# Flamingo gated cross-attention and feed-forward layer on one core: three PSUM banks in turn for the projections and the turning of x, which moves between the halves of v

## What was changed

The two projection banks and the bank for x become three banks used in turn, in the order of the list `uses`; a user waits for the reader of the use three before it. x of row b+2 is turned in slots 6 and 8 instead of 12 and 14, and rounded and split in slots 7 and 9. GpSimd normalises x of b+2 between the two halves of k's rope, and adds the residual after q's rope. VectorE's statistics move to row b+3. The loads of x and of ctx go one row further ahead and stand elsewhere in the order of the DMA issues: x ahead of q's first half, ctx last in the loop, directly ahead of the next row's stacking of k. The loop body, begun two rows ahead of the first, takes the place of the hand-written start.

```diff
-        proj_ps = [pb(f"proj_ps{t}") for t in range(TT)]
-        tr_ps = pb("tr_ps")
+        proj_ps = [pb(f"proj_ps{n}") for n in range(3)]
...
+
+        uses = [("q", 1, 0), ("q", 1, 1), ("v", 1, 0), ("x", 2, 0), ("v", 1, 1), ("x", 2, 1),
+                ("o", -1, 0), ("o", -1, 1), ("k", 2, 0), ("k", 2, 1)]
+        place = {(what, half): (n, ahead) for n, (what, ahead, half) in enumerate(uses)}
+
+        def use_of(what, b, half):
+            n, ahead = place[what, half]
+            return len(uses) * (b.row - ahead + 2) + n
+
+        def bank_of(what, b, half):
+            return proj_ps[use_of(what, b, half) % len(proj_ps)]
+
+        def former_use(what, b, half):
+
+            use = use_of(what, b, half) - len(proj_ps)
+            while use >= 0:
+                what, ahead, half = uses[use % len(uses)]
+                former = Batch(use // len(uses) - 2 + ahead)
+                if former.exists:
+                    return what, former, half
+                use -= len(proj_ps)
+            return None
...
             def body(b):
                 stack_half("k", b, 1)
                 stack_half("q", b, 1)
-                load_x(b + 2)
-                load_ctx(b + 2)
                 load_residual(b)
                 stack_half("k", b + 1, 0)
+                load_x(b + 3)
                 stack_half("q", b + 1, 0)
                 load_mask(b + 2)
                 store_x2(b + -1)
+                load_ctx(b + 3)
 
             load_weight(0)
+            load_ctx(Batch(0))
+            load_x(Batch(0))
             load_weight(1)
-            load_x(Batch(0))
-            load_ctx(Batch(0))
-            load_mask(Batch(0))
             load_weight(2)
             load_weight(3)
+            body(Batch(-2))
             body(Batch(-1))
             each_batch(body)
             body(Batch(B))
...
             def body(b):
                 rope("k", b + 1, 0)
+                normalise(b + 2, 0)
+                rope("k", b + 1, 1)
+                normalise(b + 2, 1)
                 split_out(b + -1, 2)
-                rope("k", b + 1, 1)
-                residual(b + -1)
                 rope("q", b + 1, 0)
                 split_out(b + -1, 3)
                 rope("q", b + 1, 1)
-                inverse_std(b + 2)
-                for t in range(TT):
-                    normalise(b + 2, t)
+                residual(b + -1)
                 split_ctx(b + 2)
-                for g in range(2):
-                    split_out(b, g)
-
-            first = Batch(0)
-            inverse_std(first)
-            split_ctx(first)
-            for t in range(TT):
-                normalise(first, t)
+                split_out(b, 0)
+                inverse_std(b + 3)
+                split_out(b, 1)
+
+            inverse_std(Batch(0))
+            body(Batch(-2))
...
-                    nc.scalar.activation(xnt_hi[:, 2 * u:2 * u + 2, :], tr_ps[:, :].rearrange("p (k s) -> p k s", k=2),
+                    nc.scalar.activation(xnt_hi[:, 2 * u:2 * u + 2, :], bank_of("x", b, u)[:, :].rearrange("p (k s) -> p k s", k=2),
...
                     exponentials(b, s)
                     if s in (6, 8):
                         copy_v(b + 1, (s - 6) // 2)
-                    if s in (13, 15):
-                        round_x(b + 2, (s - 13) // 2)
+                    if s in (7, 9):
+                        round_x(b + 2, (s - 7) // 2)
...
                         rope_sine("k", b + 1, 1)
-                    if s in (2, 4):
-                        rope_cos("q", b + 1, s // 2 - 1)
-                    if s in (3, 5):
-                        rope_sine("q", b + 1, s // 2 - 1)
-                    if s in (6, 7):
-                        statistics(b + 2, s - 6)
-                    if s == 6:
+                    if s == 3:
+                        rope_cos("q", b + 1, 0)
+                        rope_sine("q", b + 1, 0)
+                    if s == 4:
+                        rope_cos("q", b + 1, 1)
+                    if s == 5:
+                        rope_sine("q", b + 1, 1)
+                    if s == 7:
                         padding(b + 1)
+                    if s in (7, 9):
+                        split_x(b + 2, (s - 7) // 2)
                     if s == 8:
-                        variance(b + 2)
-                    if s == 9:
                         round_ctx(b + 2)
-                    if s in (10, 12):
-                        add_residual(b + -1, (s - 10) // 2)
                     if s == 11:
                         build_mask(b + 1)
+                    if s in (11, 12):
+                        add_residual(b + -1, s - 11)
+                    if s in (12, 13):
+                        statistics(b + 3, s - 12)
                     if s == 14:
+                        variance(b + 3)
+                    if s == 15:
                         rope_cos("k", b + 2, 0)
-                    if s in (13, 15):
-                        split_x(b + 2, (s - 13) // 2)
-                    if s == 15:
                         rope_sine("k", b + 2, 0)
...
-            round_ctx(first)
             split_weight(1)
-            for u in range(2):
-                split_x(first, u)
-            rope_cos("k", first, 0)
-            rope_sine("k", first, 0)
+            body(Batch(-2))
             split_weight(2)
             body(Batch(-1))
...
+            def wait_for_bank(what, b, half):
+
+                former = former_use(what, b, half)
+                if former is None:
+                    return
+                what, b, half = former
+                if what in "qk":
+                    pe.wait_ge(rope_read[what], b.count(2, half + 1))
+                elif what == "v":
+                    pe.wait_ge(v_copied, b.count(TT, half + 1))
+                elif what == "o":
+                    pe.wait_ge(x2_ready, b.count(TT, half + 1))
+                else:
+                    pe.wait_ge(x_split, b.count(2, half + 1))
...
                     if name == "k":
                         pe.wait_ge(weight_split, 1)
                         pe.wait_ge(ctx_split, b.count(1, 1))
-
-                        if (b + -3).exists:
-                            pe.wait_ge(x2_ready, (b + -3).count(TT, u + 1))
-                        else:
-                            pe.wait_ge(v_copied, (b + -1).count(TT, u + 1))
                     else:
                         pe.wait_ge(weight_split, 2)
                         pe.wait_ge(x_split, b.count(2, 2))
-
-                        pe.wait_ge(rope_read["k"], b.count(2, u + 1))
+                    wait_for_bank(name, b, u)
...
                     if name == "v":
                         pe.wait_ge(weight_split, 3)
                         pe.wait_ge(ctx_split, b.count(1, 1))
-
-                        pe.wait_ge(rope_read["q"], b.count(2, t + 1))
                     else:
                         pe.wait_ge(weight_split, 4)
                         pe.wait_ge(out_split, b.count(KT, KT))
-
-                        if (b + 2).exists:
-                            pe.wait_ge(v_copied, (b + 2).count(TT, t + 1))
-                        else:
-                            pe.wait_ge(x2_ready, (b + -1).count(TT, t + 1))
+                    wait_for_bank(name, b, t)
...
                 if not b.exists:
                     return
                 pe.wait_ge(xn_ready, b.count(TT, TT))
-
-                pe.wait_ge(x_split, b.count(2, u))
+                wait_for_bank("x", b, u)
...
-                    if s in (12, 14):
-                        transpose_x(b + 2, (s - 12) // 2)
+                    if s in (6, 8):
+                        transpose_x(b + 2, (s - 6) // 2)
...
-            for u in range(2):
-                transpose_x(Batch(0), u)
-            for u in range(2):
-                for tile in range(2):
-                    project_across("k", Batch(0), u, tile)
+            body(Batch(-2))
             body(Batch(-1))
...
```

More of the change, by code:

```diff
@@ L415, in copy_v @@
                     act.wait_ge(projected["v"], b.count(TT, t + 1))
-                    nc.scalar.activation(v_sb[:, b.c, t, :], proj_ps[t][:, :], ACT.Copy).then_inc(v_copied, 1)
+                    nc.scalar.activation(v_sb[:, b.c, t, :], bank_of("v", b, t)[:, :], ACT.Copy).then_inc(v_copied, 1)
             def copy_rcp(b, g):
@@ L453, in _ @@
             round_weight(1)
-            for u in range(2):
-                round_x(Batch(0), u)
+            body(Batch(-2))
             round_weight(2)
@@ L491, in split_x, with rope_product @@
                     dve.wait_ge(x_rounded, b.count(2, u + 1))
-                    nc.vector.tensor_tensor(xnt_lo[:, 2 * u:2 * u + 2, :], tr_ps[:, :].rearrange("p (k s) -> p k s", k=2),
+                    nc.vector.tensor_tensor(xnt_lo[:, 2 * u:2 * u + 2, :], bank_of("x", b, u)[:, :].rearrange("p (k s) -> p k s", k=2),
                                             xnt_hi[:, 2 * u:2 * u + 2, :].bitcast(F32), ALU.subtract).then_inc(x_split, 1)
```

(16 more changed lines are left out.)

## The program it belongs to

```python
def reference(x, ctx_1024, mask_BxS2_if1, g_xattn, g_ffn, Wq, Wk, Wv, Wo, bo, w_gate, w_up, w_down):
    # x, ctx_1024: (32, 256, 512) f32; 16 heads of 32; hidden 1536
    x = x + tanh(g_xattn[0]) * attn(layernorm(x), ctx_1024, ctx_1024, mask)
    x = x + tanh(g_ffn[0]) * ffn(layernorm(x))
    return x

def attn(Q, K, V, mask):
    q, k, v = heads(Q @ Wq.T), heads(K @ Wk.T), heads(V @ Wv.T)
    q, k = apply_rope(q), apply_rope(k)
    scores = einsum('bnhd,bmhd->bhnm', q, k) / sqrt(32)
    scores = where(mask != 0 and causal, scores, -inf)
    return einsum('bhnm,bmhd->bnhd', softmax(scores), v).reshape(b, s, d) @ Wo.T + bo

def ffn(x):
    return (silu(x @ wg.T) * (x @ wu.T)) @ wd.T
```

## The kernel as it stood

| | before |
|---|---|
| median of 3 runs | 2487.0 us |
| the profiled execution | 2485.15 us |
| its span in the profile | 2483.4 us |
| PE busy in the span | 2348.2 us, 95% |
| VectorE (DVE), ScalarE (ACT), GpSimd (POOL) busy | 1442.1, 1132.6, 874.9 us |
| PE busy in 300 to 1200 us (attention) | 861.22 of 900 us |
| DVE, ACT, POOL busy in 300 to 1200 us | 583.75, 570.65, 614.51 us |
| granted clock of TensorE in 300 to 1200 us | 1.00 |
| PE busy in 1400 to 2483 us (feed-forward) | 1078.45 of 1083 us |

### Profiler output for the unedited kernel

One profiled execution on the slowest core, in us unless ns is written; L12 is line 12 of the kernel. 1 busy time (PEld: TensorE's weight loads), 2 busy tenths in 40 slices (PEclk: granted clock), 3 DMA queues, 4 the chain that ended last, 5 costly groups with the idle time before them and its releaser, 6 DMA issues. The chain is left out here.

```text
span 2483.4 us, 51161 instructions
## 1 busy us (share of the span) xinstructions
PE 2348.2 (95%) x17786; PEld 2105.8 (85%) x17786; DVE 1442.1 (58%) x4769; ACT 1132.6 (46%) x3691; POOL 874.9 (35%) x838
## 2 busy tenths in 40 slices
PE   3999999999999999999987899999999999999999
PEld 3788888888888888888866899999999999999998
DVE  3666666666666666666646555555555555555554
ACT  1566666666666666666665322222222222222222
POOL 5667676676766766767620000000000000000000
PEclk9999999999999999999988999999999999999999
DMA  5877777777787776777744100000000000000000
GB/s 148 136 133 146 147 128 147 133 146 146 128 148 133 146 149 127 145 135 146 131 77 163 35 35 35 28 25 35 35 35 18 35 35 35 26 27 35 35 35 18
DMA packets 97410, 223.51 MB, mean 90 GB/s; under 512 B 16512, under 2 KB 21120, under 8 KB 96640
## 3 DMA queue, kind: packets, MB, share of 16 engines
q1 hardware_dynamic: 97152, 220.20, 43.2%
HBM read 85.92 MB, written 33.55 MB: 48 GB/s over the span
## 5 line engine op out<-in xcount | busy, mean ns | idle before, releaser
L1125 PE MATMUL gu_ps<-ffn_xt_hi,ffn_hi 128*128 128x256 f32 x3072 | 499.9, 284 | 8.5 <-issue 5.2
L941 ACT ACTIVATE th<-gu_ps 128x256 f32<-128x256 f32 x384 | 147.6, 384 | 765.7 <-PE gu_ps L1125 765.7
L1125 PE MATMUL gu_ps<-ffn_xt_lo,ffn_hi 128*128 128x256 f32 x3072 | 492.9, 283 | 0.0
L386 ACT ACTIVATE prob<-prob,neg_max 128x128 f32<-128x128 f32 (+1 forms) x1024 | 455.8, 449 | 63.4 <-DVE neg_max L543 57.2
L1125 PEld LDWEIGHTS gu_ps<-ffn_xt_hi,ffn_hi 128*128 128x128 f32 x3072 | 444.1, 190 | 39.3 <-issue 9.6
L1035 DVE SCALAR_TENSOR_TENSOR silu<-th,gu_ps 128x256 f32<-128x256 f32 x384 | 161.8, 421 | 492.6 <-ACT th L941 492.6
L1125 PEld LDWEIGHTS gu_ps<-ffn_xt_lo,ffn_hi 128*128 128x128 f32 x3072 | 423.4, 191 | 0.0
L921 POOL TENSOR_TENSOR ffn_rstd<-ffn_var_eps,ffn_minus_half 128x2 f32<-128x2 f32 x32 | 22.6, 707 | 1093.9 <-DVE ffn_var_eps L1017 1093.9
L401 ACT ACTIVATE probt<-probt_ps 128x384 f32<-128x384 f32 x384 | 188.7, 491 | 384.8 <-PE probt_ps L746 384.8
L543 DVE CUSTOM_DVE_ANT_0 prob<-score_ps,mask_sb 128x128 f32<-128x128 f32 (+1 forms) x1024 | 319.7, 349 | 0.2 <-PE score_ps L731 0.2
L1137 PE MATMUL down_ps<-ffn_hi,hid_lo 128*128 128x512 f32 x768 | 304.7, 397 | 0.0
(11 more groups left out here) (103 smaller groups left out, 5098.3 us busy)
## 6 DMA issues: line engine op xcount, KB each, us to landing
k_stack<-kt_hi SPq DMA_DIRECT2D x256, 128.0 KB, 4.4
q_stack<-qt_hi SPq DMA_DIRECT2D x256, 128.0 KB, 5.0
x_raw<-in_x SPq DMA_DIRECT2D x32, 512.0 KB, 8.1
ctx_raw<-in_ctx_t SPq DMA_DIRECT2D x32, 512.0 KB, 8.9
k_stack<-kt_lo SPq DMA_DIRECT2D x128, 128.0 KB, 4.6
q_stack<-qt_lo SPq DMA_DIRECT2D x128, 128.0 KB, 6.0
x_res<-in_x SPq DMA_DIRECT2D x32, 512.0 KB, 9.7
x_scratch<-x_res SPq DMA_DIRECT2D x32, 512.0 KB, 2.6
```

The source lines that it names most:

```text
L386: last = nc.scalar.activation(prob[:, h % 4, lo:hi], prob[:, h % 4, lo:hi], ACT.Exp, bias=neg_max[:, h % 4, t:t + 1], scale=-1.0, accum_ou ...
L941: nc.scalar.activation(th[:, k % 2, :], gu_ps[k % 3][:, 0:S], ACT.Tanh, scale=0.5 * DEQ).then_inc(tanh_done, 1)
L1125: last = nc.tensor.matmul(gu_ps[k % 3][:, w * S:(w + 1) * S], weights[:, k, w, i * P:(i + 1) * P], xt[:, b.c, i, :], start=(n == 0), stop= ...
```

## On the chip

New time over old: 1.0085, so slower.

| | before | after |
|---|---|---|
| median | 2488.07 us (2486.59 to 2490.78, 4 runs) | 2508.55 us (2505.15 to 2514.98, 4 runs) |
| ratio, 95% interval | | 1.0085 (1.0073 to 1.0097): slower by 20.5 us |
| the profiled execution; its span | 2485.15; 2483.4 us | 2509.12; 2507.3 us |
| a row of attention: mean; median; largest of 28 | 38.73; 38.71; 38.99 us | 39.62; 39.17; 43.71 us |
| first k-stack issue to kt_hi's cast, mean (range) | 9.1 us (8.7 to 9.7) | 9.8 us (8.9 to 11.5) |

A row is taken from one store of x2 to the next, in the timeline of the DMA issues. The last line goes by the rows in which GpSimd waited for the stacks: 27 before, 28 after.

What follows compares the result with a forecast made beforehand. TensorE was taken to bound attention, but a closed chain through GpSimd, 19.5 us plus 18.1 us of TensorE work, gave 37.7 us a row; 2 us for ctx's load made it 39.6, 26 us slower: 2508 us, range 2447 to 2540.

Steps and rivals of the forecast that it cites:

- the three stalls: TensorE's waits in attention for x's split, ctx_lo and k's sine product: 1.7 us a row, all removed by the change.
- 75 us at best: Most that 31 attention rows could give back once TensorE's three stalls, some 2.4 us a row, are gone.
- a row of 36.3 us: TensorE's own work in an attention row, 36.3 of 38.7 us; the row time if TensorE never waited.
- From slot 14 of one row to x's turning in slot 6 of the next: Chain through stack DMAs (9.4 us), k's rope (6.25 less 0.7) and x's normalising (4.15) on GpSimd: 19.5 us.
- 18.1 us of work: TensorE's work from x's turning in slot 6 to the next slot 14, closing the chain at 37.7 us a row.
- ctx's load ahead of the k stacks: 512 KB load issued directly behind the store of x2, ahead of the k stacks: delays them by an estimated 2 us.
- 39.6 us a row, 2508 us: Forecast attention row and total time: 0.8 us a row more than before, times 31, 26 us slower.
- The other side: ctx's load doesn't delay the k stacks: row 37.7 us, time 2453 us; faster by over 0.2% had chance 0.38.

## Looking back

### Why the total was right, and two of its terms were not

Main cause: the new order puts GpSimd's normalising of x behind its wait for the stack DMAs (those that copy k into the stacks for the scores), and TensorE's turning of x behind GpSimd. That closes a chain from row to row that costs more than the three stalls which the new banks remove: the mean row grew from 38.73 to 39.62 us. Normalising x before that wait, with all else as in the change, took 45 us off: 2463.81 us, faster than the kernel before.

The prediction said:

- *The three stalls go (for x's split, for ctx_lo, for k's sine product before q).* Right: none of the three is left in TensorE's (PE's) waits, where they summed to 38.8 us in 900. That this is worth 75 us at best, a row of 36.3 us, no run shows: with x normalised first, where PE's shown waits were 0.9 us a row, the mean row was 38.15 us, 0.6 us less than before.
- *From slot 14 of one row to x's turning in slot 6 of the next: 19.5 us through stacks, both halves of k's rope, and normalising.* Right: in the row read, from the first stack's issue at 582.10 us to the turning at 601.22 us were 19.1 us, and an issue follows its score by 0.5 us (620.49 to 621.01 us one row on), 19.6 us in all. Only the wait's name was another: it shows first at the scores, because VectorE needs k's second half just as late. With k's rope put ahead of all normalising the wait moved to the turning, and the time stayed at 2511.62 us.
- *From that turning to the next slot 14 TensorE has 18.1 us of work.* Too short: from the turning at 601.22 us to the score of slot 14 at 620.49 us were 19.3 us. Slot 11 took 4.05 us instead of 3.1: there VectorE's copy of the inverses of the row sums waits for GpSimd's subtraction of ctx, which in the kernel before ran at another time. The term was taken from the old order, in which these two don't meet. How much of the total it makes was not isolated: a reciprocal in place of the copy brought 2496.93 us with a shorter wait of PE there, a maximum 2517.7 us with a longer one, but both edits changed other waits too.
- *ctx's load ahead of the k stacks delays them by 2 us a row.* Mis-sized, and the larger of the two errors. With the load put back behind the stacks the kernel took 2495.77 us: 12.8 us less, 0.4 us a row. And it isn't a steady delay: the median row stayed at 39.12 us (39.17 in the changed kernel), and what vanished were the late stacks (11.1 to 11.5 us) and with them three rows of over 43 us.
- *39.6 us a row, 2508 us.* Measured 39.62 us and 2508.55 us. That the number came so close is luck: the two errors, 1.2 us too little and 1.6 us too much, nearly cancel; some 0.3 us of the mean row is not accounted for. The direction rests on them as well: with 0.4 us for ctx's load in place of 2 the prediction's own sum is 38.1 us a row, a gain. The start took 2.5 us more, the end 3.8 us less. The prediction's sums are loose by a few tenths too: its terms from the DMAs to slot 6 add up to 19.1 us (the time from the score to the issue isn't among them), 19.5 and 18.1 to 37.6, and 39.6 less 38.7 is 0.9 us a row, 28 us in 31 rows.
- *The other side: no delay by ctx's load would make it 2453 us.* Wrong with it: without that delay the kernel stays slower than before, 2495.77 us against 2488.69 us of the kernel before in runs beside it (ratio 1.0024, 1.0012 to 1.0035).

A cost that the prediction hadn't at all: in three rows the stacks came more than 11 us after their issue, TensorE ran dry for 2.5 to 2.8 us, and the granted clock then fell as low as 0.50 in windows of 3 us. These three rows hold 14.6 of the 25 us that 28 rows lost. Without the load ahead of the stacks, and likewise with x normalised first, no row was that long.

### What to carry to other kernels

When a change frees the engine that bounds a stage, follow each reordered engine once around the loop, from row to row, and add up the longest closed chain with its DMA landings; here that gave the part from the DMAs to slot 6 within 0.1 us in the row read. Work that needs nothing from a DMA belongs ahead of the wait for it, not behind; here the order was worth 45 us. And take the other part of the chain from the new overlaps, not from the old row: a piece that held nothing up in the old order may now stand beside an instruction that blocks it.

### What the runs showed of the hardware

VectorE's copy of 128x256 f32 within SBUF, which spreads the inverses of the row sums, took 0.28 us at best and up to 2.26 us. In the changed kernel the copy at 612.83 us ended 0.15 us after the GpSimd instruction that was running when it started; the kernel before shows the same gap in nearly all of its 43 copies of more than 0.35 us, beside shorter GpSimd instructions (longest copy 1.32 us). The section Who interferes with whom of the page SBUF — State Buffer of the Trainium skill says that a copy in a two-port mode, or an operation with two SBUF inputs against a GpSimd instruction that reads SBUF, takes a port pair that it shares with GpSimd, and that the later one waits the other out in full. The trace agrees: the copy and the maximum of two inputs were stretched, and the reciprocal with one input took 1.74 to 1.75 us in all 128 cases, beside the subtraction of ctx too. In which mode the copy ran, no run shows.

The spread of the stacks' landing was not expected either: 8.7 to 9.7 us before, 8.9 to 11.5 us with one more load of 512 KB issued ahead of them, 9.1 to 9.9 us with that load behind. The mean moved by 0.2 us, the worst by 1.6 us; it was the worst that cost.

A short wait of TensorE was not always followed by a lower clock. Behind 2.5 to 2.8 us in the changed kernel, and behind 1.9 to 2.1 us with k's rope put ahead of all normalising, windows of 3 us show a granted clock of 0.50 to 0.89; behind 2.54 us with the copy written as a maximum (the score at 602.77 us) the next two windows show 1.00.
